# Three passes per chunk instead of two in the adjacency product of a two-layer graph network

## What was changed

In `chunk`, the products of a chunk come in three passes of eight: feat_hi x adj_hi, feat_lo x adj_hi, feat_hi x adj_lo. The first product of a row (`start`) is now one of feat_hi. `hi_used` is counted after the sixteenth product instead of the twenty-third. The wait for `feat_lo` stands ahead of the second pass, and that for `adj_lo` after sixteen products instead of eight.

```diff
                         pe.wait_ge(feat_hi_ready, CH * (g // ROWS) + k + 1)
+                    for j in range(JB):
+                        for h in range(FH):
+                            product(parity, h, k, j, feat_hi, adj_hi, start=(k == 0 and j == 0))
+                    if isinstance(g, int) and g % ROWS == 0:
                         pe.wait_ge(feat_lo_ready, CH * (g // ROWS) + k + 1)
                     for j in range(JB):
                         for h in range(FH):
-                            product(parity, h, k, j, feat_lo, adj_hi, start=(k == 0 and j == 0))
+                            last = product(parity, h, k, j, feat_lo, adj_hi)
+                    last.then_inc(hi_used, 1)
                     pe.wait_ge(lo_ready, CH * g + k + 1)
 
                     for j in range(JB):
                         for h in range(FH):
-                            last_hi = product(parity, h, k, j, feat_hi, adj_hi)
                             last = product(parity, h, k, j, feat_hi, adj_lo, stop=(k == CH - 1 and j == JB - 1))
-                    last_hi.then_inc(hi_used, 1)
                     last.then_inc(chunk_used, 1)
```

## The program it belongs to

```python
def _L0_gnn_ref(input, adj, W, b):
    h = jnp.einsum('ni,oi->no', input, W) + b
    return adj @ h

def _L1_gnn_ref(x, adj, W, b):
    deg = adj.sum(axis=1)
    dis = (deg + EPS) ** (-0.5)
    a_norm = dis[:, None] * adj * dis[None, :]
    h = a_norm @ x
    return h @ W.T + b

x = _layernorm(x + _L0_gnn_ref(x, adj, L0_gnn_W, L0_gnn_b), axis=-1)
x = _layernorm(x + _L1_gnn_ref(x, adj, L1_gnn_W, L1_gnn_b), axis=-1)
```

## Baseline

| What | Value |
|---|---|
| median of three runs | 762.32 us (761.93 to 763.9) |
| the profiled execution's own time | 762.56 us |
| its span | 760.6 us |
| PE (matmul) busy | 745.7 us, 98% |
| PEld (weight load) busy | 623.6 us, 82% |
| DVE (VectorE) busy | 557.6 us, 73% |
| ACT (ScalarE) busy | 324.3 us, 43% |
| granted TensorE clock, mean | 0.998 |

### Profiler output for the unedited kernel

One profiled execution on the slowest core, in us unless ns is written; L12 is line 12 of the kernel. 1 busy time (PEld: TensorE's weight loads), 2 busy tenths in 40 slices (PEclk: granted clock), 3 DMA queues, 4 the chain that ended last, 5 costly groups with the idle time before them and its releaser, 6 DMA issues.

```text
span 760.6 us, 9344 instructions
## 1 busy us (share of the span) xinstructions
PE 745.7 (98%) x3456; PEld 623.6 (82%) x3456; DVE 557.6 (73%) x591; ACT 324.3 (43%) x292; POOL 0.2 (0%) x4
## 2 busy tenths in 40 slices
PE   6999999999999999999999999999999999999996
PEld 5788888888888888888878888888888888888885
DVE  5999999888898988999899654645546356454544
ACT  5543534425344343533567335343443534434352
POOL 0000000000000000000000000000000000000000
PEclk9999999999999999999999999999999999999999
DMA  8944645544454464444556546455454644646420
GB/s 299 389 182 176 214 131 207 217 167 172 172 203 171 166 221 166 170 162 183 205 216 227 173 162 246 165 199 216 162 197 165 234 179 165 201 189 217 165 84 28
DMA packets 34083, 143.80 MB, mean 189 GB/s; under 512 B 8336, under 2 KB 16528, under 8 KB 17936
## 3 DMA queue, kind: packets, MB, share of 16 engines
q1 hardware_dynamic: 34064, 143.54, 52.9%
HBM read 139.26 MB, written 4.26 MB: 189 GB/s over the span
## 4 chain that ended last, share of the span: by engine, by line
PE 95%; DVE 2%; DMA 1%; SPq 1%; ACT 1%; issue 0%; DVEq 0%
PE gathered L587 89%; PE lin L613 5%; DMA raw<-adj_t 1%; SPq L209 0%; SPq L210 0%; DVE adj_lo L362 0%; DVE deg_acc L375 0%; ACT adj_hi L249 0%; DVE feat_lo L496 0%; DVE summed L564 0%; ACT done L351 0%; DVE deg_acc L381 0%; DVE gath_lo L410 0%; ACT gath_hi L256 0%; DVE stats L569 0%
## 5 line engine op out<-in xcount | busy, mean ns | idle before, releaser
L362 DVE TENSOR_TENSOR adj_lo<-raw,adj_hi 128x2048 fp32r<-128x2048 f32 x126 | 288.3, 2288 | 159.4 <-ACT adj_hi L249 156.9
L587 PE MATMUL gathered<-adj_hi,feat_hi 128*128 128x512 f32 x1024 | 398.0, 390 | 7.0 <-ACT adj_hi L297 6.7
L587 PE MATMUL gathered<-adj_lo,feat_hi 128*128 128x512 f32 x1024 | 397.5, 389 | 0.0
L249 ACT CAST adj_hi<-raw 128x2048 fp32r<-128x2048 f32 x126 | 241.2, 1914 | 350.2 <-PE gathered L587 311.2
L587 PE MATMUL gathered<-adj_hi,feat_lo 128*128 128x512 f32 x1024 | 256.1, 390 | 1.3 <-ACT adj_hi L249 0.7
L587 PEld LDWEIGHTS gathered<-adj_hi,feat_hi 128*128 128x128 f32 x1024 | 192.6, 188 | 47.7 <-ACT adj_hi L297 6.7
L587 PEld LDWEIGHTS gathered<-adj_lo,feat_hi 128*128 128x128 f32 x1024 | 192.5, 188 | 39.9
L587 PEld LDWEIGHTS gathered<-adj_hi,feat_lo 128*128 128x128 f32 x1024 | 191.4, 188 | 41.1 <-ACT adj_hi L249 1.1
L375 DVE TENSOR_TENSOR deg_acc<-deg_acc,raw 128x2048 f32<-128x2048 f32 x48 | 109.7, 2284 | 0.0
L256 ACT CAST gath_hi<-gathered 128x1024 fp32r (+1 forms) x15 | 15.2, 1016 | 58.6 <-PE gathered L587 58.6
L613 PE MATMUL lin<-w_hi,gath_hi 128*128 128x256 f32 x124 | 35.1, 283 | 0.1
(11 more groups left out here) (48 smaller groups left out, 157.4 us busy)
## 6 DMA issues: line engine op xcount, KB each, us to landing
raw<-adj_t SPq DMA_DIRECT2D x126, 1024.0 KB, 4.8
out<-done SPq DMA_DIRECT2D x7, 512.0 KB, 3.7
rows<-x SPq DMA_DIRECT2D x6, 512.0 KB, 9.7
raw<-adj_t SPq DMA_DIRECT2D x8, 256.0 KB, 5.4
rows<-x SPq DMA_DIRECT2D x8, 128.0 KB, 4.5
done<-w_t SPq DMA_DIRECT2D x1, 512.0 KB, 11.6
deg_four<-deg_turned SPq DMA_DIRECT2D x32, 2.0 KB, 1.7
out<-done SPq DMA_DIRECT2D x4, 128.0 KB, 1.7
```

The costliest lines, as they stand in the source:

```text
L249: nc.scalar.copy(adj_hi[:, k % SPLIT, :], raw[:, k % RAW, :]).then_inc(hi_ready, 1)
L362: nc.vector.tensor_tensor(adj_lo[:, k % SPLIT, :], raw[:, k % RAW, :], adj_hi[:, k % SPLIT, :].bitcast(F32), ALU.subtract).then_inc(lo_rea ...
L587: return nc.tensor.matmul(half(gathered, parity, h, WIDE), half(feat, k * JB + j, h, P), half(adjacency, k % SPLIT, j, WIDE), start=start, ...
```

## Timing with the edit

Change in run time: -0.2%.

The changed kernel takes 761.35 us (median of 22 runs, 760.45 to 762.73), the kernel before 762.91 us in 22 runs beside it. The ratio is 0.998, 95% interval 0.9974 to 0.9985: 1.1 to 2.0 us faster, and within 0.3% of the time before. The profiled execution after has a span of 759.7 us against 760.6 us.

A forecast was written before the change was run, and what follows sets the result against it. TensorE was taken as the bound, busy in 745.7 of 760.6 us, so only removed waits could win: 0.63 + 0.43 + 0.2 = 1.3 us. 762.3 - 1.3 = 761.0 us, range 760.0 to 762.7 us.

The forecast's parts named there:

- No change of the step: All chunks on TensorE: the new order keeps the 0.227 us spacing of products, no gain and no loss.
- the feared loss from parting neighbours with the same weights: Neighbouring products sharing a feat_hi block: 5 ns for each of some 2,000, 10 us slower, 772 us; chance of slower 0.05.
- The earlier release of adj_hi is worth nothing: ScalarE casts some eight products sooner, but TensorE waits for that cast only once, 0.7 us at the start, which stays.
- The two waits go: TensorE's waits for feat_lo at the change of layer, 0.6 us, and for adj_lo, 0.2 us, disappear.
- both terms: Change of layer: 0.63 us wait plus 0.43 us from a slow chunk; the wait for adj_lo: 0.2 us.

## Looking back

### Why the prediction was right

The forecast was 761.0 us, in a range of 760.0 to 762.7 us, no change by the 0.3% bound. Measured were 761.35 us against 762.91 us for the kernel before, ratio 0.998 (0.9974 to 0.9985): 1.5 us faster. That the forecast comes within 0.4 us is in part luck: its base, the median of three runs, was 762.3 us, 0.6 us lower than what was measured beside the change, and its gain of 1.3 us was somewhat small.

**The main cause.** TensorE is busy for 98% of the span, and its time per chunk does not change: 24 products, 5.44 us in either order. What changed is that the tiles that VectorE makes, feat_lo and adj_lo, are asked for eight products later than they were, 1.8 us. Two chunks had waited for them: chunk 1 of the row in which the second layer begins, and chunk 2 of the first row. With the new order in every changed chunk but those two the kernel took 762.94 us, ratio 1.0002 (0.9993 to 1.0011): the gain is gone. In the traces the first of the two is worth 1.20 us and the second 0.52 us. The device time tells the whole gain from none; for either chunk by itself it is too coarse, and their shares rest on the traces.

**No change of the step: right.** The forecast read it from the kernel before, where the pass that alternates weights and the pass that does not took the same 0.227 us a product. After the change all passes take 1.98 us for eight, and the feared loss from parting neighbours with the same weights (772 us) did not come true. That price was itself too high: 5 ns on some 2,000 products, where only every second product of that pass, some 1,000 in all, had the weights of the one before it, so 5 us.

**The earlier release of adj_hi is worth nothing: right.** With the release put back to the twenty-third product, the kernel took 761.23 us, ratio 0.9976. ScalarE's waits for TensorE ahead of its two tiles, adj_hi and gath_hi, went from 290.8 and 82.4 us to 314.9 and 58.6 us, the same sum; TensorE waited for neither after the start.

**The two waits go: right, but both terms were too small.** At the change of layer the forecast counted 0.63 us of idle time and 0.43 us of a slow chunk, 1.06 us; the stretch from the first product of the linear layer to the next chunk but one fell from 9.54 to 8.34 us, 1.20 us. The missing 0.14 us lie in the overlap: the last linear product started at 386.34 us with a step of 0.12 us, so the next product could have started at 386.46 us, while the listed idle time counts only from the end of that product at 386.62 us. From 386.46 us to the next chunk at 393.12 us are 6.66 us; the same chunk took 5.47 us after. In the first row the forecast counted only the listed 0.2 us for adj_lo; the chunk fell from 6.09 to 5.57 us. A wait costs more than its listed length, since the products around it no longer overlap: behind that wait the first product took 0.50 us instead of 0.39 us. The sum of the traces is 1.7 us instead of 1.3 us; the measured interval, 1.1 to 2.0 us, holds both.

**What was not seen.** The gain at the change of layer needs the new order in the chunks behind it too. With the new order in chunk 1 of that row alone the stretch was 1.20 us shorter, but chunks 3 and 4 of the row took 5.73 and 5.91 us instead of 5.44 us and gave 0.76 us back; the kernel took 762.35 us, ratio 0.9991 (0.9982 to 1.0). VectorE ended adj_lo for these two chunks at 399.69 and 405.58 us, and the pass that needs it after eight products began 0.06 us behind each. With the new order in all chunks adj_lo ended just as late, at 399.55 and 405.44 us, and the pass that needs it after sixteen products, at 401.30 and 406.74 us, did not wait.

**Which half of the change does it.** With the new order kept and feat_lo waited for ahead of the first pass, the kernel took 762.59 us, ratio 0.9992 (0.9983 to 1.0001), and in its trace that stretch was 0.31 us shorter than before instead of 1.20 us. So most of the gain there comes from waiting for feat_lo only behind the pass of feat_hi x adj_hi.

### What to carry to other kernels

On an engine that is busy without gaps, a new order of its work, as long as it leaves the step of the products alone, can win no more than the waits that the trace lists, with the overlap lost around each of them; read those from the starts of neighbouring groups, not from the idle column. Put first the work whose inputs are ready first, in every stage that may be late: a wait taken away in one place comes back at the next where the supplier, not the consumer, sets the pace. Waits of an engine whose results come in time for the engine that sets the pace, such as ScalarE's 300 us here, are no reason to expect anything.

### What the runs showed of the hardware

Past the start and away from waits, the step of a 128x512 float32r product is 0.227 us in every order of weights and PSUM halves that was run, and that of a 128x256 one 2.87 us / 24 = 0.120 us. The Trainium skill, page "TensorE: Matmul & The Clock Gate", section "Back-to-back issue gap", gives N / 2.4 + 2.5 ns for a single product, an estimate of 216 ns at 512 columns and 109 ns at 256, and a sustained 131 ns at 512; the traces here show 227 and 120 ns, and no step near 131 ns at 512 columns.

The first products of an execution step by 0.43 us up to 9 to 12 us, and from then on by 0.227 us. 512 columns at 1.2 GHz would take 0.43 us, but the granted clock in the profile shows 1.00, that is 2.4 GHz, all the while. With 14 products on zeros ahead of them the first real ones step by 0.227 us at once, so the slow step goes with the first products that an execution runs, and not with these tiles. The Trainium skill, page "TensorE: Matmul & The Clock Gate", Part 1 on the clock gate, says that the array starts at the lower clock and that activity releases it; the steps agree, the granted clock of the profile does not show it.

No cost of these slow products shows in the time of this kernel: without them chunks 0 and 1 of the first row ended 1.6 us sooner (last two products at 17.51 us instead of 19.08 us), but TensorE waited 1.97 us instead of 1.05 us for the cast of the next load, and that cast began when the load landed, at 18.14 us instead of 18.78 us. The ratio was 0.999 (0.9978 to 1.0002) against 0.998 for the change with them.
